# A layer of feed-forward, attention, feed-forward on one core: W1 as the stationary side of the first product, and VectorE's routing pieces of attention placed behind other pairs

### What is the reference?

```python
# x: (16, 256, 128) f32; 4096 tokens of 128
def ffn(x, Wr, br, W1, b1, W2, b2):           # 8 experts, each takes its tokens (top 1)
    xt = x.reshape(-1, 128)
    probs = softmax(xt @ Wr + br); gate = max(probs); idx = argmax(probs)
    h1 = maximum(einsum('th,ehf->etf', xt, W1) + b1[:, None, :], 0.0)   # 128 -> 512
    ye = einsum('etf,efh->eth', h1, W2) + b2[:, None, :]                # 512 -> 128
    y  = einsum('te,eth->th', one_hot(idx), ye) * gate[:, None]
    return y.reshape(x.shape)

def attn(x, Wq, Wk, Wv, Wo):                  # 16 heads of 64, rotary q and k
    q, k, v = heads(x @ Wq), heads(x @ Wk), heads(x @ Wv)
    a = softmax(rope(q) @ rope(k).T / 8)
    return (a @ v) @ Wo

x = x + 0.5 * ffn(layernorm(x), ...)
x = x + attn(layernorm(x), ...)
x = x + 0.5 * ffn(layernorm(x), ...)          # the same weights as the first
```

### What was edited?

In the feed-forward W1 is loaded once as f32 and is no longer split. ScalarE copies the 512 columns of the tile's expert into a tile at a fixed place (`W1_tile`), and TensorE multiplies it, in four pieces of 128 columns as the stationary side, with the turned x as the moving side; h comes out turned, so the four transposes of h and the copy between go. VectorE copies the turned x (`XT`) in place of ScalarE. HT has four buffers in place of two. In attention the two multiplies and sums of a batch go to pairs 5 (multiply), 6 (sum), 7 (multiply) and 0 of the next batch (sum), and in the last three batches to a list of slots of their own; the aggregate and norm of 20 tiles move into the slots of batches 4 and 5. The diff, cut:

```diff
@@ -109,7 +109,7 @@
         con = sb("con", [P, C_ALL])
         X = sb("X", [P, TILES, D])
         XN = sb("XN", [P, TILES, D + 1])
-        W1_hi = sb("W1_hi", [P, EXPERTS * DFF], F32R)
+        W1 = sb("W1", [P, EXPERTS * DFF])
         W2 = sb("W2", [P, EXPERTS * FC * D])
         b1_rows = sb("b1_rows", [EXPERTS * FC, P])
         b1_col = sb("b1_col", [P, EXPERTS * FC])
@@ -137,11 +137,10 @@
 
         XG = sb("XG", [P, RING, D + 1])
         token = sb("token", [P, NG], U32)
-        XT_hi = sb("XT_hi", [P, 2, P], F32R)
-        XT_lo = sb("XT_lo", [P, 2, P], F32R)
+        XT = sb("XT", [P, 2, P])
+        W1_tile = sb("W1_tile", [P, 2, DFF])
         shared = sb("shared", [P, 4 * DFF])
-        Hs = shared[:, 0:2 * DFF].rearrange("p (r f) -> p r f", r=2)
-        HT = shared[:, 2 * DFF:4 * DFF].rearrange("p (r c t) -> p r c t", r=2, c=FC)
+        HT = shared[:, :].rearrange("p (r c t) -> p r c t", r=RING, c=FC)
         Y = sb("Y", [P, RING, D])
 
         xn = sb("xn", [P, QT, D])
...
@@ -354,30 +346,22 @@
 
                 pe.wait_ge((s.ht_out, s.ht_out_act)[r % 2], 2 * q + r // 2 + 1)
 
-            def slot(q, r, w1=True, th=True, tx=True, w2=True, ahead=True, ranks=False):
+            def slot(q, r, w1=True, tx=True, w2=True, ahead=True, ranks=False):
 
                 j, p = q * RING + r, r % 2
                 if w1:
-                    e = expert(r)
-                    pe.wait_ge(s.xt_lo_out, j + 1)
+                    pe.wait_ge(s.w1_set, j + 1)
+                    pe.wait_ge(s.xt_out, j + 1)
                     if not (isinstance(j, int) and j < 2):
-                        pe.wait_ge(s.h_out, j - 1)
-                    for a, (xs, ws) in enumerate(((XT_hi, W1_hi), (XT_hi, W1_lo), (XT_lo, W1_hi))):
-                        mm = pe.matmul(bank[1 + p][:, :], xs[:, p, :], ws[:, bass.ds(e * DFF, DFF)],
-                                       start=(a == 0), stop=(a == 2))
+                        ht_ready(q, r - 2)
+                    for c in range(FC):
+                        mm = pe.matmul(bank[1 + p][:, c * P:(c + 1) * P], W1_tile[:, p, c * P:(c + 1) * P], XT[:, p, :],
+                                       start=True, stop=True)
                     mm.then_inc(s.h_mm, 1)
                     if ahead:
                         load_expert(q, r + 1)
-                if th:
-                    pe.wait_ge(s.h_out, j)
-                    if not (isinstance(j, int) and j < 3):
-                        ht_ready(q, r - 3)
-                    for c in range(FC):
-                        mm = pe.transpose(bank[3 + (1 - p)][:, c * P:(c + 1) * P],
-                                          Hs[:, 1 - p, c * P:(c + 1) * P], ident)
-                    mm.then_inc(s.ht_mm, 1)
                 if ranks:
-                    pe.wait_ge(s.xt_lo_out, j + 1)
+                    pe.wait_ge(s.xt_out, j + 1)
                     rank(pe, s, 1, 1, X_BANK[0], X_BANK[0], P)
                 if tx:
                     turn_x(j + 2, (r + 2) % RING, q + (r + 2) // RING)
@@ -387,21 +371,20 @@
                     if not (isinstance(j, int) and j < 4):
                         pe.wait_ge(s.y_out, j - 3)
                     for c in range(FC):
-                        mm = pe.matmul(bank[5 + p][:, 0:D], HT[:, p, c, :],
+                        mm = pe.matmul(bank[5 + p][:, 0:D], HT[:, (r - 2) % RING, c, :],
                                        W2[:, bass.ds(e2 * (FC * D) + c * D, D)],
                                        start=(c == 0), stop=(c == FC - 1))
                     mm.then_inc(s.y_mm, 1)
 
             pe.wait_ge(s.routed, PARTS if n == 0 else 1)
             if n == 0:
-                pe.wait_ge(w1_lo_set, 2)
                 pe.wait_ge(ffn_w_in, 16)
...
@@ -478,10 +461,6 @@
                             act.activation(Wr_all[:, k * 4 * P:(k + 1) * 4 * P], bank[(2, 7)[k]][:, :], ACT.Copy
                                            ).then_inc(wr_all_set, 1)
                 act_sqrt(act, of_part(0, 1), s.var_ready, 2, s.sqrt_ready)
-                act.wait_ge(w1_in, 16 * 2)
-                for k in range(2):
-                    act.activation(W1_hi[:, k * W1_HALF:(k + 1) * W1_HALF], W1_raw[k], ACT.Copy
-                                   ).then_inc(w1_hi_set, 1)
                 exps(act, s, 0, 0)
                 for g in range(TOKENS[0][1] // ROW, TILES // ROW):
                     turned_out(act, s, g)
...
@@ -495,42 +474,42 @@
             def expert(r):
                 return act.snap(experts[r % RING], min_val=0, max_val=EXPERTS - 1)
 
-            def copy_x(j, p):
-                act.wait_ge(s.xt_mm, j + 1)
+            def copy_w1(q, r):
+
+                j, p = q * RING + r, r % 2
+                e = expert(r)
                 if not (isinstance(j, int) and j < 2):
                     act.wait_ge(s.h_mm, j - 1)
-                act.activation(XT_hi[:, p, :], bank[X_BANK[p]][:, 0:P], ACT.Copy).then_inc(s.xt_hi_out, 1)
-
-            def relu(q, r, ahead=True):
+                act.activation(W1_tile[:, p, :], W1[:, bass.ds(e * DFF, DFF)], ACT.Copy).then_inc(s.w1_set, 1)
+
+            def relu(q, r):
                 j, p = q * RING + r, r % 2
                 e = expert(r)
-                act.wait_ge(s.ht_mm, j + 1)
-                if not (isinstance(j, int) and j < 2):
-                    act.wait_ge(s.y_mm, j - 1)
+                act.wait_ge(s.h_mm, j + 1)
+                if not (isinstance(j, int) and j < RING):
+                    act.wait_ge(s.y_mm, j - 3)
                 for c in range(FC):
-                    ins = act.activation(HT[:, p, c, :], bank[3 + p][:, c * P:(c + 1) * P], ACT.Relu,
+                    ins = act.activation(HT[:, r, c, :], bank[1 + p][:, c * P:(c + 1) * P], ACT.Relu,
                                          bias=b1_col[:, bass.ds(e * FC + c, 1)])
                 ins.then_inc(s.ht_out_act, 1)
+
+            def slot(q, r, w1=True, ahead=True):
+                if w1:
+                    copy_w1(q + (r + 2) // RING, (r + 2) % RING)
+                if r % 2 == 1:
+                    relu(q, r)
                 if ahead:
-                    load_expert(q, r + 2)
-
-            def slot(q, r, xt=True, rl=True, ahead=True):
-                j, p = q * RING + r, r % 2
-                act.wait_ge(s.h_mm, j + 1)
-                if not (isinstance(j, int) and j < 2):
-                    act.wait_ge(s.ht_mm, j - 1)
-                act.activation(Hs[:, p, :], bank[1 + p][:, :], ACT.Copy).then_inc(s.h_out, 1)
-                if xt:
-                    copy_x(j + 2, p)
-                if rl and r % 2 == 0:
-                    relu(q - 1 if r == 0 else q, (r - 1) % RING, ahead)
+                    load_expert(q + 1, r)
 
             act.wait_ge(s.routed, PARTS if n == 0 else 1)
-            load_expert(0, 1)
-            copy_x(0, 0)
-            copy_x(1, 1)
+            if n == 0:
+                act.wait_ge(w1_in, 16)
             for r in range(RING):
-                slot(0, r, rl=r >= 1)
+                load_expert(0, r)
+            copy_w1(0, 0)
+            copy_w1(0, 1)
+            for r in range(RING):
+                slot(0, r)
                 if n == 1 and r == 3:
                     act_sqrt(act, of_part(1, 1), s.var_ready, 2, s.sqrt_ready)
             if n == 0:
...
@@ -590,15 +566,6 @@
             for t in tiles:
                 dve.tensor_scalar(XN[:, t, 0:D], X[:, t, :], mv[:, t, 0:1], rstd[:, t:t + 1],
                                   ALU.subtract, ALU.mult).then_inc(s.normed, 1)
-
-        def split_w1(dve):
-
-            dve.wait_ge(w1_in, 16 * 2)
-            dve.wait_ge(w1_hi_set, 2)
-            for k in range(2):
-                cols = slice(k * W1_HALF, (k + 1) * W1_HALF)
-                dve.tensor_tensor(W1_lo[:, cols], W1_raw[k], W1_hi[:, cols].bitcast(F32), ALU.subtract
-                                  ).then_inc(w1_lo_set, 1)
 
         def te(ap):
...
@@ -783,14 +749,14 @@
                 route_best(dve, s, 1, 1)
             if j == 8:
                 route_one_hot(dve, s, 1, 1)
-            if j in (9, 10, 13, 15):
-                first = TOKENS[1][1] + 2 * (9, 10, 13, 15).index(j)
+            if j in (9, 10, 11, 15):
+                first = TOKENS[1][1] + 2 * (9, 10, 11, 15).index(j)
                 normalise(dve, s, range(first, first + 2))
-            if j == 11:
+            if j == 12:
                 wide = len(tiles_of(1, 1)) * EXPERTS
                 left = bank[X_BANK[0]][:, P:P + 2 * wide]
                 route_counts(dve, s, 1, 1, left[:, 0:wide], left[:, wide:2 * wide])
-            if j == 12:
+            if j == 13:
                 route_tiles(dve, s, 1, 1)
             if j == 14:
                 route_places(dve, s, 1, 1)
@@ -814,25 +780,24 @@
                 j, p = q * RING + r, r % 2
                 if p == 0:
                     e = expert(r)
-                    dve.wait_ge(s.ht_mm, j + 1)
-                    if not (isinstance(j, int) and j < 2):
```

(141 more changed lines are left out.)

### Where does the old version spend its time?

One profiled execution on the slowest core, in us unless ns is written; L12 is line 12 of the kernel. 1 busy time (PEld: TensorE's weight loads), 2 busy tenths in 40 slices (PEclk: granted clock), 3 DMA queues, 4 the chain that ended last, 5 costly groups with the idle time before them and its releaser, 6 DMA issues.

```text
span 1028.4 us, 23301 instructions
## 1 busy us (share of the span) xinstructions
PE 917.8 (89%) x6273; PEld 674.6 (66%) x6274; DVE 697.0 (68%) x1829; ACT 627.0 (61%) x1922; POOL 364.3 (35%) x406
## 2 busy tenths in 40 slices
PE   3449998889999998999999999999999899899894
PEld 3439996556666665666666666666666566489783
DVE  6825566756868777676776767767688887577454
ACT  1326664666666666666766676666775576566462
POOL 0474140662233232322323232233323266334633
PEclk9569999999999998999999999999999999999998
DMA  9962231322212221121122212221121122112234
GB/s 300 286 144 71 65 96 33 93 63 52 52 43 49 51 51 37 46 52 46 46 51 51 49 43 51 50 51 45 48 52 42 44 66 76 34 53 67 67 95 143
DMA packets 79561, 73.41 MB, mean 71 GB/s; under 512 B 13680, under 2 KB 57744, under 8 KB 79504
## 3 DMA queue, kind: packets, MB, share of 16 engines
q1 hardware_dynamic: 74896, 63.30, 24.2%
q0 software_dynamic: 4608, 9.46, 3.1%
HBM read 20.24 MB, written 18.92 MB: 38 GB/s over the span
## 4 chain that ended last, share of the span: by engine, by line
PE 69%; DVE 10%; issue 7%; POOL 5%; ACT 4%; DMA 3%; DVEq 1%; SPq 1%; ACTq 0%; POOLq 0%
PE bank L1020 11%; PE bank L1011 11%; PE bank L1038 10%; PE bank L390 8%; PE bank L994 7%; PE bank L366 6%; PE bank L1000 4%; PE bank L376 4%; PE bank L1046 3%; PE bank L1028 3%; DVE prod L743 2%; POOL grouped_x L911 2%; ACT E L1156 1%; DVE negmax L1242 1%; POOL XN L948 1%
## 5 line engine op out<-in xcount | busy, mean ns | idle before, releaser
L1366 POOL TENSOR_TENSOR qk<-qk,w_raw 128x512 f32<-128x512 f32 x128 | 163.3, 1276 | 479.1 <-DMA w_raw<-rot_w 479.0
L1156 ACT ACTIVATE E<-bank,negmax 128x256 f32<-128x256 f32 x512 | 238.0, 477 | 25.5 <-DVE negmax L1242 17.4
L1242 DVE TENSOR_REDUCE negmax<-bank 128x2 f32<-128x512 f32 x256 | 163.8, 681 | 82.0 <-PE bank L1011 82.0
L1020 PE MATMUL bank<-con,E 128*128 128x128 f32 x1024 | 165.5, 285 | 16.6 <-ACT w_raw L1149 5.3
L1020 PEld LDWEIGHTS bank<-con,E 128*128 128x128 f32 x1024 | 108.0, 141 | 96.4 <-issue 95.7
L1011 PE MATMUL bank<-qk 64*128 64x256 f32 x1024 | 147.5, 407 | 2.8 <-POOL qk L1366 2.8
L1235 DVE TENSOR_TENSOR qk<-bank,con 128x512 f32<-128x512 f32 x128 | 87.8, 686 | 70.4 <-PE bank L994 67.5
L1011 PEld LDWEIGHTS bank<-qk 64*128 64x128 f32 x1024 | 89.4, 188 | 58.3 <-issue 38.2
L1149 ACT ACTIVATE ET<-bank 128x512 f32<-128x512 f32 x128 | 76.5, 598 | 82.1 <-PE bank L1020 82.1
L1149 ACT ACTIVATE w_raw<-bank 128x512 f32<-128x512 f32 x128 | 76.6, 599 | 76.6 <-PE bank L1020 76.5
L1156 ACT ACTIVATION_READ_ACCUMULATOR E<-bank,negmax 128x1 f32 x512 | 108.0, 211 | 0.0
(11 more groups left out here) (138 smaller groups left out, 1651.6 us busy)
## 6 DMA issues: line engine op xcount, KB each, us to landing
w_raw<-rot_w SPq DMA_DIRECT2D x512, 64.0 KB, 2.0
XG<-grouped_x SPq DMA_DIRECT2D x48, 64.5 KB, 1.9
grouped_x<-blank SPq DMA_DIRECT2D x2, 1536.0 KB, 11.1
XG<-grouped_x SPq DMA_DIRECT2D x48, 64.0 KB, 1.9
grouped_y<-Y SPq DMA_DIRECT2D x48, 64.0 KB
grouped_x<-blank SPq DMA_DIRECT2D x1, 2064.0 KB, 21.9
X<-in_x SPq DMA_DIRECT2D x4, 512.0 KB, 7.2
XN<-results SPq DMA_DIRECT2D x8, 256.0 KB, 3.7
```

The costliest lines, as they stand in the source:

```text
L1020: mm = pe.transpose(bank[T_BANK][:, kt * SEQ + t * P:kt * SEQ + (t + 1) * P], E[:, g % 2, x, t, kt * P:(kt + 1) * P], ident)
L1156: ins = act.activation(E[:, p, x, t, :], bank[2 * p + x][:, t * SEQ:(t + 1) * SEQ], ACT.Exp, bias=negmax[:, p, x, t:t + 1], accum_out=tota ...
L1242: dve.tensor_reduce(negmax[:, p, x, :], bank[2 * p + x][:, :].rearrange("p (t s) -> p t s", t=QT), AX.X, ALU.max, negate=True).then_inc(ma ...
L1366: pool.tensor_tensor(pair, pair, w_raw[:, g % 2, :], ALU.add).then_inc(qk_set, 1)
```

### How long did it take before?

| | before |
|---|---|
| time, median of 3 runs | 1032.44 us (1030.48 to 1034.99) |
| profiled execution | 1030.21 us, span 1028.4 us |
| PE busy | 917.8 us (89%) |
| PE weight loads | 674.6 us (66%) |
| DVE busy | 697.0 us (68%) |
| ACT busy | 627.0 us (61%) |
| POOL busy | 364.3 us (35%) |
| chain that ended last, by engine | PE 69%, DVE 10%, issue 7%, POOL 5%, ACT 4%, DMA 3% |

### What was predicted before the run?

The prediction took TensorE to bound both feed-forwards and nearly all of attention. Savings of 13 + 9 us in the feed-forwards and 14 us in attention, 36 us, took 1032 to 996 us, range 981 to 1012.

### Did it help?

Run time went down by 3.4%.

| | before | after |
|---|---|---|
| time, median | 1032.45 us (4 runs, 1030.48 to 1034.99) | 997.89 us (4 runs, 995.51 to 999.50) |
| ratio | | 0.9662, 95% interval 0.9633 to 0.9691 |
| span of the profiled execution | 1028.4 us | 993.7 us |
| PE, DVE, ACT, POOL busy (us) | 917.8, 697.0, 627.0, 364.3 | 890.2, 692.0, 602.2, 361.7 |

What follows compares the result with a forecast made beforehand.

Steps and rivals of the forecast that it cites:

- 22 us on the two feed-forwards (13 and 9): Both feed-forwards: the shorter tile saves 13 us in the first and 9 us in the second.
- 14 on attention: Attention: moved multiply and sums 7 us, spread norm 4 us, late batches with routing 3 us.
- A tile would fall from 2.13 to about 1.85 us: Feed-forward tile on TensorE: 0.89 for W2, 0.13 for the transpose of x, 0.81 to 0.89 for W1.
- up to 18 us: First feed-forward: upper saving, in place of 13 us, if the products overlap well.
- The way to a loss that was named: Copy and ReLU chain fails to keep two tiles ahead, tiles take 2.4 us, attention's ropes slip: 1045 us; slower 0.04.
- The first feed-forward would save 13 us: First feed-forward: 48 tiles, each 0.28 us shorter, save 13 us.
- The second would save 9 us: Second feed-forward: VectorE's routing and GpSimd's scatters, the last holding back tile 32's load, leave 9 of 13 us.
- Half of the 1.21 us multiply would come back in 12 batches, 7 us: Attention: moving one multiply and the sums behind other pairs gives about half of 1.21 us per batch.
- The late batches would give 3 us: Attention's late batches, those with routing: the change saves 3 us there.
- Spreading the norm would give 4 of 5.9 us: Attention, aggregate and norm between batches: spreading the norm recovers 4 of the 5.9 us.
- W1's split hides behind GpSimd's first scatters: Work ahead of the first feed-forward: W1's split is already hidden, so removing it gives nothing.

### Why was the prediction right in its sum and wrong in its parts?

The prediction was 996 us (981 to 1012), the time is 997.89. Of 36 us forecast, 34.6 came, and that close a number was luck. It had put 22 us on the two feed-forwards (13 and 9) and 14 on attention; the spans show 4.3 and 8.2 us for the feed-forwards, 1.1 us ahead of them, and 21 us for attention, of which 2.6 lie in batches 0 and 1. With VectorE's pieces in attention put back alone, the new feed-forwards staying, the kernel took 1020.31 us, 0.9862 (0.9845 to 0.9878) of the time before, so the feed-forwards were worth 14 us and not 22, and attention about 21 and not 14. Two errors cancelled.

**The main cause of the outcome.** A good half of the gain is the order of VectorE's work in attention (18.6 of 34.7 us in batches 2 to 14). Its multiply (1.28 us) and sum (1.22 us) no longer stand back to back ahead of the row maxima of the scores, behind which VectorE makes the product that TensorE waits for. At the turn of a batch that slot of TensorE fell from 5.41 to 4.73 us. With these pieces alone back in pairs 6 and 7 the kernel took 1014.82 us, 0.981 (0.9794 to 0.9826) of the time before, a steady batch 43.28 us in place of 42.59, and batches 13 and 14 took 8.4 us more together. The rest is the shorter tile: TensorE bounds the feed-forward, and the tile fell from 2.13 to 1.89 us.

Point by point:

- *A tile would fall from 2.13 to about 1.85 us, by W1 in four f32 products of the form that W2 had.* The mechanism is right, the size a little off (the terms named for it give 1.83 to 1.91 us): 0.89 us for W1, 0.11 for the transpose of x, 0.89 for W2, together 1.89. The saving was 0.24 us and not 0.28, 11.4 us over 48 tiles. The "up to 18 us" named beside it does not follow from these terms: a tile of 1.83 us would give 14.4. The way to a loss that was named, a tile of 2.4 us because the chain of copy and ReLU does not keep up, did not occur: 30 of the first 33 tiles took 1.90 us or less.
- *The first feed-forward would save 13 us.* This step failed: it saved 4.3 us from its first product to attention's first maximum. The forecast multiplied the saving by all 48 tiles and asked of ScalarE only whether it fitted, not of VectorE in the last third, where each tile also brings the adding of finished rows to x, a wait for their gather and the statistics. There ten tiles took 2.26 us on average. With VectorE's ReLUs moved to ScalarE, the same ten took 19.1 us in place of 22.6, so 3.5 us were lost to VectorE. A second stop of 5.4 us (1.7 us before the change) came ahead of the product of tile 46: VectorE waited, before its ReLU of tile 44, for a square root that ScalarE now takes one tile later, after another ReLU, and TensorE waited for VectorE. With the root one tile earlier the stop was 2.5 us. Stretch by stretch, from product to product with W1: the first 33 tiles gave 7.9 us, the next ten cost 0.9 more than before, the last four 3.7 more, and the way from there to attention's first maximum 1.0 less, together 4.3. In four other runs' traces with the same first feed-forward the saving was 2.4 to 4.0 us, so 4.3 is at the upper end.
- *The second would save 9 us, of possible 13, since GpSimd's scatters hold back tile 32.* It saved 8.2 us, of 11.4 that the tiles could give. GpSimd alternates stores and scatters at 2.55 us a pair, and from tile 18 on that does not get faster with the tiles: the gap between ScalarE's work for two successive tiles there grew from 6.7 to 10.6 us, and TensorE's wait for the load from 3.6 to 6.5 us. Started two stores earlier, the scatters cut this wait to 3.8 us, so this reading is shown and not only argued.
- *Half of the 1.21 us multiply would come back in 12 batches, 7 us.* The steady batch gave 0.71 us, more than half; but batches 2 and 3, where VectorE also adds rows of the first feed-forward to x in pairs 0 and 1, became 0.3 to 0.4 us slower, a cost that the forecast did not see. The multiply one slot earlier, behind pair 6, gave almost nothing, since TensorE's own work makes that slot 5.67 us long. Multiplies and sums are worth 4.9 us in batches 2 to 12.
- *The late batches would give 3 us.* Of the terms of attention this one was mis-sized most: batches 13 and 14 gave 7.7 us in the trace of after, and 8.4 us were lost when multiplies and sums alone went back. Routing work and the two pairs of multiply and sum had met in the same slots, and TensorE stood 6.5 us for VectorE's product, 3.9 of them in one go; after, it stood 0.8 us.
- *Spreading the norm would give 4 of 5.9 us.* By batches 4 and 5 it gives 5.7 us with the multiplies and sums in the old places and 2.9 us with them in the new ones, so in the traces the terms are not additive. By whole times it gives 5.5 and 6.3 us, the latter uncertain by about 3.5. That the sum ahead of the norm made part of the stop is argued, not shown.
- *W1's split hides behind GpSimd's first scatters.* The tiles began only 1.1 us earlier without it. That is within what the start varies by: the first product with W1 came at 65.8 us before and at 64.7 after, and in six further kernels with the new feed-forward at 64.8 to 67.8 us. So no gain is shown, though the scatters beside the split took longer (below).

What stays open: batch 1 gave 2.6 us in the trace of after, but took 42.1 to 44.7 us in runs with the same code, so I don't count it to the change. Whether the pieces had to be split, or whether it was enough to keep both out of the short slot at the turn of a batch, was not tried: back to back behind pair 6 they cost next to nothing. Removal of the new limits together was not tried.

### What carries over to other kernels?

Where VectorE feeds TensorE's critical loop in every slot, look at the side work that stands in one piece ahead of what TensorE waits for, and at how long TensorE makes that slot; the busy share does not show it (VectorE was 68% busy before and 70% after). In this kernel 2.5 us in one piece delayed TensorE in a slot of 4.73 us and not in one of 5.67. Put such work into the long slots, or split it at its natural joint. When the bounding engine's step gets shorter, look at each stretch of the loop with its own side work, and at fixed-rate helpers such as indirect DMAs, before multiplying the saving by the number of steps. After moving an engine's work to another, check what one-off operations (a square root with its table load) now stand behind.

### What did the runs show of the hardware that was not expected?

- GpSimd's indirect DMAs took longer beside a subtraction of VectorE with two inputs in SBUF. Timelines of before, VectorE (W1's split) and GpSimd (the scatters):

```profile
38.22 2.29 DVE L600 TENSOR_TENSOR W_lo<-E,W_hi 128x2048 fp32r<-128x2048 f32 x1
40.43 2.28 DVE L600 TENSOR_TENSOR W_lo<-V,W_hi 128x2048 fp32r<-128x2048 f32 x1
```
```profile
38.40 2.96 POOL L911 DMA_INDIRECT grouped_x<-XN,place  x1 [0.30 <-issue]
41.66 1.90 POOL L911 DMA_INDIRECT grouped_x<-XN,place  x1 [0.30 <-issue]
43.86 0.96 POOL L911 DMA_INDIRECT grouped_x<-XN,place  x1 [0.30 <-issue]
```

  Two scatters took 2.96 and 1.90 us while VectorE subtracted with two inputs in SBUF; without the split, in the kernel after and in six variants of it, the same two took 0.96 to 0.97 us each. The Trainium skill, "SBUF — State Buffer", section "Who interferes with whom", says that a VectorE instruction with two SBUF inputs contends with a GpSimd instruction that reads SBUF; the trace agrees with that, as 2.9 us lost over two scatters. The same section tells of a probe in which `tensor_tensor` did not stall a DMA; for these indirect DMAs the measurement says otherwise. DMA traffic does not explain it, with 319 GB/s from 38.2 to 42.8 us before and 321 after; that something else of the kernel before slowed them is not ruled out, as no run put back the split alone.

- A table load of ScalarE stood in the middle of the stop at the end of the first feed-forward of after, where VectorE waited 3.77 us for the square root behind it:

```profile
156.82 1.28 ACT L440 ACT_TABLE_LOAD   x1
158.11 0.21 ACT L440 ACTIVATE ln<-ln 128x12 f32<-128x12 f32 x1
```

  The Trainium skill, "ScalarE: Activation LUTs", section "What ACT_TABLE_LOAD costs", gives about 1283 ns for the load; the trace agrees with 1.28 us.

- A stop costs more than its length. Granted clock and busy time of after around that stop (window, us, busy of PE, PEld, DVE, ACT, POOL, clock, DMA share, GB/s):

```profile
161.40:163.40 2.00, 1.95 (x9) 1.98 (x10) 1.68 (x7) 0.00 (x0) 0.00 (x0) 0.50 0.11 33
163.40:164.60 1.20, 1.20 (x9) 1.20 (x9) 0.96 (x4) 0.00 (x0) 0.00 (x0) 0.63 0.24 68
164.60:165.60 1.00, 1.00 (x11) 1.00 (x11) 0.77 (x4) 0.00 (x0) 0.00 (x0) 1.00 0.00 0
```

  After TensorE had done nothing for 5.4 us, the granted clock was 0.50 (1.2 GHz) and the four products with W1 took 2.04 us in place of 1.06; the clock was back at 1.00 (2.4 GHz) from 164.6 us on. The same is seen behind the 6.5 us wait for tile 32: from 940.3 to 944 us the clock was 0.50, and a tile's four products with W2 and four with W1 took 1.89 and 1.71 us in the chain, where they take 0.89 at full clock.
